# Message terms of att_hi first, those of att_lo last, and the attention sums ahead of z_lo

### Which function is being tuned?

```python
h = relu(layernorm(x))
# layer 0: adj plays the part of the mixing weight wm
scores = q[:, None, :] + k[:, :, None]                 # q = wq.h, k = wk.h
att = softmax(where(scores > 0, scores, 0.01 * scores))  # 512 x 512
agg = einsum('bcn,bmn->bcm', h, att)
x = x + relu(einsum('oc,bcm->bom', adj, agg) + bm)
h = relu(layernorm(x))
# layer 1: two graph kernels from z_l = h W_lang and z_g = h W_grav
K = w_l * row_stochastic(relu(cosine(z_l))) + (1 - w_l) * row_stochastic(exp(-dist(z_g) / (2 s^2)))
x = x + (K @ (h W_V)) W_O
```

### Which lines change?

VectorE forms the three attention sums right after `attention()` in turns 1 to 3, ahead of z_lo of the second weight; in turn 0 they stay behind att_lo. TensorE's messages are cut into two functions: the terms that read att_hi, and the term that reads att_lo. In turns 1 to 3 the att_hi terms of row tile 0 come first, then the column sums, the att_hi terms of row tile 1, the att_lo terms of the first two depths, the spread of the reciprocals, and the att_lo terms of the last two depths. Turn 0 keeps its order and calls the new functions.

```diff
+                if has_a and t > 0:
+                    attention_sum()
                 if has_b:
                     z_low(1, 1)
                 if has_a:
                     attention_low(0)
                     attention_low(1)
-                    attention_sum()
+                    if t == 0:
+                        attention_sum()
...
-                def messages(ct, first, last):
+                def high_messages(pair, ct):
                     outs = slice(ct * P, (ct + 1) * P)
-                    return product(bank[:, message_bank(a, ct), :],
-                                   [((ah_hi[:, n, outs], ah_lo[:, n, outs]),
-                                     (att_hi[:, n, :], att_lo[:, n, :])) for n in range(first, last)],
-                                   begins=first == 0, ends=last == DT)
+                    dst = bank[:, message_bank(a, ct), :]
+                    pe.wait_ge(ah_split[pair], a_count)
+                    pe.wait_ge(att_hi_made[pair], a_count)
+                    for n in (2 * pair, 2 * pair + 1):
+                        nc.tensor.matmul(dst, ah_lo[:, n, outs], att_hi[:, n, :], start=n == 0, stop=False)
+                        nc.tensor.matmul(dst, ah_hi[:, n, outs], att_hi[:, n, :], start=False, stop=False)
+
+                def low_messages(pair, ct):
+                    outs = slice(ct * P, (ct + 1) * P)
+                    dst = bank[:, message_bank(a, ct), :]
+                    pe.wait_ge(att_split[pair], a_count)
+                    for n in (2 * pair, 2 * pair + 1):
+                        last = nc.tensor.matmul(dst, ah_hi[:, n, outs], att_lo[:, n, :], start=False, stop=n == DT - 1)
+                    if pair == 1:
+                        last.then_inc(msg_ready[ct], 1)
...
                 if has_a and t > 0:
-                    pe.wait_ge(ah_split[0], a_count)
-                    pe.wait_ge(att_split[0], a_count)
                     if has_b:
                         pe.wait_ge(z_split[0][1], b_count)
                     if has_k:
                         pe.wait_ge(kt_split, k_count)
-                    messages(0, 0, DT // 2)
-
-                    pe.wait_ge(ah_split[1], a_count)
-                    pe.wait_ge(att_split[1], a_count)
-                    messages(0, DT // 2, DT).then_inc(msg_ready[0], 1)
+                    high_messages(0, 0)
+                    high_messages(1, 0)
                     sum_attention()
                     if has_b:
                         pe.wait_ge(z_split[0][0], b_count)
-                    messages(1, 0, DT // 2)
+                    high_messages(0, 1)
+                    high_messages(1, 1)
+                    low_messages(0, 0)
+                    low_messages(0, 1)
                     pe.wait_ge(inv_cols_made, a_count)
                     spread(bank[:, 3, :], inv_cols, inv_rows_ready)
-                    messages(1, DT // 2, DT).then_inc(msg_ready[1], 1)
+                    low_messages(1, 0)
+                    low_messages(1, 1)
```

More of the change, by code:

```diff
@@ L1194, in next_features @@
                     return last
[L1196 to L1221, removed]
                 def features_tail():
@@ L1250, in _ @@
                     fold_high_terms(2, FOLD_EARLY)
-                    first_messages()
+                    for pair in range(2):
+                        for ct in range(CT):
+                            high_messages(pair, ct)
+                    for pair in range(2):
+                        for ct in range(CT):
+                            low_messages(pair, ct)
                     sum_attention()
```

### Where does the old version spend its time?

How to read it: one execution, slowest core, us unless ns; L and a number is a source line. 1 busy time by engine, 2 the same in 40 slices (tenths; PEclk the granted TensorE clock), 3 DMA queues, 4 the chain that set the end, 5 groups by cost and what they waited for, 6 DMA issues and landing times.

```text
span 176.5 us, 2872 instructions; the slowest of 8 cores (174.6 to 176.5 us)
## 1 busy us (share of the span) xinstructions
PE 166.8 (94%) x1100; PEld 149.3 (85%) x1100; DVE 136.1 (77%) x328; ACT 85.7 (49%) x148; POOL 22.4 (13%) x46
## 2 busy tenths in 40 slices
PE   6799989889999999999999999998999999999990
PEld 6787868689978989999889889996799899997780
DVE  0799979989997895897898849966839896338981
ACT  3487717595973513466925143555064344432310
POOL 1405053210050130002000400000001300002000
PEclk9999999999999999999999999999999999999999
DMA  6898460300000020000011000000020000000033
GB/s 126 274 315 265 137 188 9 119 0 6 0 0 0 23 99 0 0 4 0 0 62 62 0 0 0 4 0 0 9 113 0 0 0 6 0 0 2 0 119 123
DMA packets 3326, 9.11 MB, mean 52 GB/s; under 512 B 496, under 2 KB 752, under 8 KB 3312
## 3 DMA queue, kind: packets, MB, share of 16 engines
q1 hardware_dynamic: 3168, 8.91, 15.7%
q10 hardware_dynamic: 144, 0.00, 0.0%
HBM read 6.82 MB, written 2.10 MB: 51 GB/s over the span
## 4 chain that ended last, share of the span: by engine, by line
PE 79%; DVE 10%; DMA 3%; ACT 2%; issue 1%; POOL 1%; SPq 0%; POOLq 0%
PE bank L242 20%; PE bank L244 19%; PE bank L243 19%; PE bank L1018 8%; PE bank L1136 4%; PE bank L1137 4%; DMA inv_sum<-in_adj_t 3%; PE bank L1154 2%; PE bank L1175 2%; DVE att L870 2%; DVE att_lo L237 1%; ACT h_hi L465 1%; ACT normed L465 1%; DVE z_lo L237 1%; DVE ht_lo L237 1%
## 5 line engine op out<-in xcount | busy, mean ns | idle before, releaser
L242 PE MATMUL bank<-ht_hi,w_lo 128*128 128x256 f32 x128 | 36.7, 287 | 0.6 <-DVE ht_lo L767 0.6
L244 PE MATMUL bank<-ht_hi,w_hi 128*128 128x256 f32 x128 | 36.0, 282 | 0.0
L243 PE MATMUL bank<-ht_lo,w_hi 128*128 128x256 f32 x128 | 36.0, 281 | 0.0
L242 PEld LDWEIGHTS bank<-ht_hi,w_lo 128*128 128x128 f32 x128 | 24.1, 188 | 0.9 <-issue 0.8
L243 PEld LDWEIGHTS bank<-ht_lo,w_hi 128*128 128x128 f32 x128 | 24.1, 189 | 0.1
L244 PEld LDWEIGHTS bank<-ht_hi,w_hi 128*128 128x128 f32 x128 | 24.1, 188 | 0.0
L237 DVE TENSOR_TENSOR z_lo<-bank,z_hi 128x512 fp32r<-128x512 f32 x16 | 10.9, 684 | 8.1 <-ACT z_hi L525 8.1
L1137 PE MATMUL bank<-z_half,z_hi 128*128 128x256 f32 x64 | 15.5, 283 | 0.0
L1136 PE MATMUL bank<-z_hi,z_lo 128*128 128x256 f32 x64 | 15.5, 283 | 0.0
L242 PE MATMUL bank<-wvo_hi,ht_lo 128*128 128x512 f32 x32 | 13.5, 422 | 0.0
L525 ACT ACTIVATE z_hi<-bank 128x512 fp32r<-128x512 f32 x16 | 9.4, 589 | 8.2 <-PE bank L244 8.2
(11 more groups left out here) (179 smaller groups left out, 422.0 us busy)
## 6 DMA issues: line engine op xcount, KB each, us to landing
xs<-in_x SPq DMA_DIRECT2D x3, 512.0 KB, 3.7
y_gram<-in_w_fold SPq DMA_DIRECT2D x2, 512.0 KB, 7.4
y_gram<-in_w_lang_t SPq DMA_DIRECT2D x2, 512.0 KB, 4.9
out_x<-x SPq DMA_DIRECT2D x2, 512.0 KB, 2.8
out_x<-x SPq DMA_DIRECT2D x3, 256.0 KB, 3.7
xs<-in_x SPq DMA_DIRECT2D x2, 256.0 KB, 4.1
lang_grav<-in_w_fold SPq DMA_DIRECT2D x1, 512.0 KB, 9.5
x<-in_w_fold SPq DMA_DIRECT2D x1, 512.0 KB, 10.5
```

What stands on the lines that cost most here:

```text
L242: nc.tensor.matmul(dst, lhs_lo, rhs_hi, start=(begins and n == 0), stop=False)
L243: nc.tensor.matmul(dst, lhs_hi, rhs_lo, start=False, stop=False)
L244: last = nc.tensor.matmul(dst, lhs_hi, rhs_hi, start=False, stop=(ends and n == len(pairs) - 1))
```

### How long did it take before?

| what | before |
|---|---|
| median of 3 runs (lowest to highest) | 178.69 us (177.78 to 194.06) |
| the profiled execution's own time | 178.21 us |
| its span on the slowest core (all cores) | 176.5 us (174.6 to 176.5) |
| TensorE busy (matmul) | 166.8 us, 94% of the span |
| VectorE busy | 136.1 us, 77% |
| ScalarE busy | 85.7 us, 49% |
| GpSimd busy | 22.4 us, 13% |
| chain that ended last, shares | TensorE 79%, VectorE 10%, DMA 3%, ScalarE 2% |

### Did it help?

The edit saved 1.0% of the run time.

The kernel after the change takes 177.07 us at the median of 7 runs, the kernel before, timed beside it, 178.37 us. The ratio is 0.9898, with a 95% interval of 0.9869 to 0.9928: about 1 per cent faster, 0.0102 x 178.37 = 1.8 us, between 1.3 and 2.3. Executions near 194 us, which both kernels show and in which the chip granted some cores a lower clock, are left out of the ratio.

A forecast was written before the change was run, and what follows sets the result against it. TensorE, busy almost without a break from about 36 us, was taken to set the time. Gains of 1.05 us in turn 3 and 0.5 in turn 1 sum to 1.55, perhaps 0.2 more, giving 176.9 us, range 175.7 to 178.5.

The forecast's parts named there:

- Only TensorE's idle time can be gained: Turns 1 to 3: same matmuls, weight loads and elementwise operations, so the change pays only where TensorE stands still.
- Turn 3 gives about 1.05 us: Turn 3: 0.87 us lost before the first message matmul and 0.17 before the column sums, about 1.05 us gained.
- turn 1 0.5: Turn 1: 0.18 us named idle, 0.16 more by starts, and an equally long pause before the sums; 0.5 us gained.
- perhaps 0.2 more where the small matmuls of the sums start late: Eight small sum matmuls on TensorE start late; perhaps 0.2 us more gained.
- att_lo comes about 0.4 us later in turn 3: Turn 3, VectorE: most of the attention sums fits in 1.65 us idle before z_lo; att_lo only some 0.4 us later.
- its readers about 4 us later: Turn 3, TensorE: the matmuls reading att_lo now come about 4 us later.
- The late finish of the first row tile stays hidden: Messages are finished later relative to TensorE, but the y products, nearly 4 us, cover that.
- The counter-case: Late row tile 0 delays scaling and normalised nodes, TensorE waits 1 us a turn: 181.7 us; over 2% slower had chance 0.04.

### Why was the prediction right?

The prediction was 176.9 us, 1 per cent faster, and 177.07 us came out. That the two lie within 0.2 us is in part luck: the forecast started from 178.69 us, and from the 178.37 us timed beside the result the same sum gives 176.6 to 176.8. The main cause of the measured outcome is that in two of the three turns TensorE, which sets the time from about 36 us on, stood still because the messages asked for att_lo, and then the column sums for the attention sums, before VectorE had made them. These two waits and the slow start behind them cost 1.25 us in turn 3 and 0.71 in turn 1. The stages around the messages show it: 7.71, 7.09 and 8.34 us in turns 1 to 3 before, 7.00, 7.09 and 7.09 after. Moving only z_lo of the second weight behind att_lo and the sums on VectorE, with TensorE's order untouched, gave the same stages and 176.6 us against 178.3.

- **Only TensorE's idle time can be gained.** Right: the counts of matmuls, weight loads and elementwise instructions are equal, and no stage without a wait changed (turn 2: 7.09 us in both).
- **Turn 3 gives about 1.05 us, turn 1 0.5, and perhaps 0.2 more where the small matmuls of the sums start late.** Right in the mechanism, a little small: 1.25 and 0.71, 1.96 in all against 1.55 to 1.75. The pauses measure as forecast: 0.87 and 0.17 us in turn 3, 0.34 and 0.17 in turn 1 (from the last z product to the first message 0.46 before and 0.12 after). The 0.2 came too: from the sums to the message behind them 0.91 us passed after a wait (125.84 to 126.75 in turn 3) and 0.81 without one (123.56 to 124.37), 0.10 there and 0.12 in turn 1. What was left out is the price of starting the messages again: the first message after a wait was 0.31 us ahead of the second (122.82 to 123.13), and is 0.23 ahead in the kernel after (121.74 to 121.97), 0.08 in each of the two turns. That makes 0.87 + 0.17 + 0.10 + 0.08 = 1.22 us for turn 3 and 0.34 + 0.17 + 0.12 + 0.08 = 0.71 for turn 1.
- **With the change in turn 3 alone** the kernel took 177.16 us, 1.2 us less than before, which bears out how the gain is shared among the turns.
- **att_lo comes about 0.4 us later in turn 3, its readers about 4 us later.** Right in kind: it was complete at 123.96 us against 123.85 before (0.32 us later if counted from the k product's last matmul, which starts 0.21 earlier), and its first reader moved from 123.13 to 126.32, 3.2 us; 4 was too much, but 2.4 us are left between the value and its reader.
- **The late finish of the first row tile stays hidden.** Right: in turn 2 the scaling of the messages starts 0.10 us ahead of the first y product (93.38 and 93.48) instead of 0.57 (93.13 and 93.70), so 0.47 us later relative to TensorE, and TensorE shows no new wait behind it. The counter-case, 1 us a turn lost there, did not come.
- **What the prediction did not see:** the change is two moves that need each other. The new order of the messages with VectorE's old order took 184.9 us, VectorE's new order with the old messages 181.4 us, and both together 177.1, against 178.3 before. In the first, TensorE reaches the column sums after 8 message matmuls instead of 12 and waits up to 1.9 us for the adds; in the second, the adds delay att_lo where VectorE has no idle time (turn 1), and TensorE waits 2.0 us. On cores that kept their full clock the stages grew by 2.43 and 1.59 us; the rest of the loss is a granted clock that fell behind such waits on other cores.

### What carries over to other kernels?

When two engines work through ordered lists, compare for each joint the time at which a value is asked for with the time at which it is made, and move the value or its reader past work that nobody needs soon: here one move of z_lo on VectorE was worth as much as the new order of TensorE's terms and the move of the sums together. Half of such a reordering can cost more than the whole gains, so judge the halves before you take one for the cause. On an engine that sets the time, measure a stage from start to start, and put the price of restarting on top of the named wait.

### What did the runs show of the hardware?

A wait on TensorE could cost more than its length. Where TensorE stood 2.0 us in turn 1 (the sums moved, the messages not), four of eight cores fell to the lower clock behind it and four did not. With the new order of the messages and VectorE's old list, seven of eight fell behind a wait of 1.9 us in turn 3, three behind one of 1.3 us in turn 1, and none behind one of 0.5 us in turn 2. On core 3 of the kernel with the sums moved (timeline) the level changes in the middle of the messages and comes back while they go on:

```profile
53.21 0.47 PE L242 MATMUL bank<-att_hi,ah_lo 128*128 128x512 f32 x1 [2.00 <-issue]
...
53.98 0.40 PE L242 MATMUL bank<-att_hi,ah_lo 128*128 128x512 f32 x1
54.22 0.58 PE L243 MATMUL bank<-att_lo,ah_hi 128*128 128x512 f32 x1
54.60 0.63 PE L244 MATMUL bank<-att_hi,ah_hi 128*128 128x512 f32 x1
55.03 0.63 PE L242 MATMUL bank<-att_hi,ah_lo 128*128 128x512 f32 x1
```

Starts go from 0.24 us apart (53.98 to 54.22) to 0.43 (54.60 to 55.03). The stage took 10.82 us there and 9.26 us on core 2, which waited as long and kept its clock: 1.56 us for the clock alone. With the new order of the messages alone, turn 3's stage took 9.21 us on the core that kept its clock, about 1.6 us more on three cores and 3.2 us more on four. The waits of 0.7 us and less in the kernel before left the clock at 1.00 in all three stages on every core, so a regained clock is no part of this change's gain. The Trainium skill, "TensorE: Matmul & The Clock Gate", section "Wait — 56ns, not 53.3ns?", gives 426.7 ns from start to start at 512 columns on the lower level and 215.7 ns on the upper one; the trace has 0.43 us, which agrees, and 0.23 us, which is a little longer. What decides which cores fall was not tried and stays open.
